# Attention steps in groups of four over three PSUM places, with queries and keys loaded at other points

**Profiler page.** The page is one execution under the profiler, slowest core; times in us unless marked ns, Lnnn a source line. Parts: engine busy times, 40 slices in busy tenths (PEclk is TensorE's granted clock), DMA queues, the critical chain, the costliest instruction groups (busy, mean ns, idle before and its releaser), DMA issues.

```text
span 761.6 us, 9280 instructions; the slowest of 8 cores (756.6 to 761.6 us)
## 1 busy us (share of the span) xinstructions
PE 735.0 (97%) x3482; PEld 503.9 (66%) x3482; DVE 469.4 (62%) x526; ACT 327.6 (43%) x437; POOL 214.0 (28%) x145
## 2 busy tenths in 40 slices
PE   1899999999899999999999999999999999999998
PEld 0688888889555555555554688688888975555456
DVE  4865842026577887887877763874310566878682
ACT  0623533111455666556667520524321035655750
POOL 0122223000344444444444030150420023444500
PEclk9999999999999999999999999999999999999999
DMA  8288589756754666465625542177767389975622
GB/s 244 63 255 270 152 238 332 216 181 156 230 182 141 202 139 207 122 215 136 210 91 181 194 160 76 56 188 220 252 214 244 88 261 292 246 229 172 172 97 83
DMA packets 62237, 141.00 MB, mean 185 GB/s; under 512 B 10320, under 2 KB 28880, under 8 KB 60240
## 3 DMA queue, kind: packets, MB, share of 16 engines
q1 hardware_dynamic: 57584, 135.38, 58.8%
q0 software_dynamic: 2880, 4.87, 2.4%
q10 hardware_dynamic: 1728, 0.15, 0.2%
HBM read 105.47 MB, written 35.13 MB: 185 GB/s over the span
## 4 chain that ended last, share of the span: by engine, by line
PE 94%; DMA 3%; DVE 1%; issue 1%; SPq 0%; POOL 0%; ACT 0%; DVEq 0%; ACTq 0%; POOLq 0%
PE ps L724 17%; PE ps L652 15%; PE ps L654 15%; PE ps L653 15%; PE ps L692 10%; PE ps L711 9%; PE ps L714 9%; DMA R<-r_scratch 2%; PE ps L804 2%; DMA attn<-in_x 2%; PE ps L738 1%; PE ps L772 0%; PE ps L811 0%; DVE images L1285 0%; SPq L421 0%
## 5 line engine op out<-in xcount | busy, mean ns | idle before, releaser
L1136 DVE TENSOR_REDUCE nmax<-ps 128x1 f32<-128x1024 f32 x144 | 175.9, 1224 | 135.4 <-PE ps L692 135.2
L965 ACT ACTIVATE R_float<-ps 128x1024 f32<-128x1024 f32 x144 | 142.2, 1023 | 123.6 <-PE ps L714 123.5
L652 PE MATMUL ps<-R 128*128 128x512 f32 (+1 forms) x456 | 168.0, 368 | 2.3 <-DVE R L1292 2.3
L654 PE MATMUL ps<-R 128*128 128x512 f32 (+1 forms) x456 | 167.2, 367 | 0.0
L653 PE MATMUL ps<-R 128*128 128x512 f32 (+1 forms) x456 | 167.0, 366 | 0.0
L724 PE MATMUL ps<-R_float,images 128*64 128x512 f32 x576 | 139.0, 604 | 0.0
L652 PEld LDWEIGHTS ps<-R 128*128 128x128 f32 x456 | 85.7, 188 | 22.6 <-issue 7.8
L1425 POOL TENSOR_TENSOR accs<-accs,R_float 128x1024 f32<-128x1024 f32 x32 | 76.7, 2396 | 82.9 <-DVE accs L1155 82.9
L692 PE MATMUL ps<-Kmax,R 128*128 128x512 f32 x288 | 96.7, 418 | 0.0
L711 PE MATMUL ps<-R 128*128 128x512 f32 x288 | 92.7, 403 | 4.0 <-DMA R<-r_scratch 4.0
L653 PEld LDWEIGHTS ps<-R 128*128 128x128 f32 x456 | 85.7, 188 | 14.9
(11 more groups left out here) (74 smaller groups left out, 782.8 us busy)
## 6 DMA issues: line engine op xcount, KB each, us to landing
wraw<-in_wqkv SPq DMA_DIRECT2D x18, 768.0 KB, 7.7
R<-r_scratch SPq DMA_DIRECT2D x54, 256.0 KB, 4.6
k_scratch<-R SPq DMA_DIRECT2D x12, 1024.0 KB, 5.9
R<-k_scratch SPq DMA_DIRECT2D x24, 512.0 KB, 6.7
R<-q_scratch SPq DMA_DIRECT2D x18, 512.0 KB, 5.7
R<-q_scratch SPq DMA_DIRECT2D x32, 256.0 KB, 4.1
q_scratch<-R SPq DMA_DIRECT2D x12, 512.0 KB, 8.9
r_scratch<-R SPq DMA_DIRECT2D x24, 256.0 KB, 6.4
```

Of the source, the lines that this page charges most:

```text
L652: pe.matmul(out, a[0], b[0], start=first, stop=False)
L654: return pe.matmul(out, a[1], b[0], start=False, stop=last)
L965: act.activation(probs[u], D(u % 2), ACT.Exp, scale=SCALE).then_inc(probs_ready, 1)
L1136: dve.tensor_reduce(nmax[:, n % 2, j:j + 1], D(1) if spare and j % 2 else D(2), AX_X, ALU.max, negate=True).then_inc(max_taken, 1)
```

**Starting point.**

- time, median of 3 (lowest to highest): 764.87 us (764.47 to 765.87)
- profiled execution: its own time / span of the slowest core: 763.38 / 761.6 us
- spans of the 8 cores: 756.6 to 761.6 us
- PE busy: 735.0 us, 97%
- DVE busy: 469.4 us, 62%
- ACT busy: 327.6 us, 43%
- POOL busy: 214.0 us, 28%
- chain that ended last: PE 94%, DMA 3%, DVE 1%
- maxima: DVE L1136, x144: 1224 ns each
- exponentials: ACT L965, x144: 1023 ns each
- weight load ahead of a maximum (PEld L692): 188 ns
- values: PE L724, x576: 604 ns each, 139.0 us

**Task.**

```python
qkv = x @ Wqkv                       # (B, S, 3, 12, 64), S = 1024; layer 1 adds a bias
rel_h = jnp.einsum('bhwc,hkc->bhwk', r_q, Rh)
rel_w = jnp.einsum('bhwc,wkc->bhwk', r_q, Rw)
bias = rel_h[..., :, None] + rel_w[..., None, :]
scores = scale * jnp.einsum('bqc,bkc->bqk', q, k) + bias
attn = jax.nn.softmax(scores, axis=-1)
out = jnp.einsum('bqk,bkc->bqc', attn, v)
x = x + (out @ Wproj + bproj)
```

**Modification.** TensorE works in groups of four steps (in twos in the first half of a layer's first pass). A group fills eight tiles in three PSUM pairs, in the order maximum, scores, scores, maximum, scores, maximum, scores, maximum, each behind its own wait, and then takes the values of four steps. In the last two passes, where maxima run out, the scores use all three pairs. The accumulators of odd and even steps change places from pass to pass. The other engines' orders are written out by pass. The maxima's queries are issued behind the landing of the row, the second pair's queries, codes and keys are loaded while V is computed, and the last QKV chunk is split into another slot and later on ScalarE; in the first pass the second set gets one copy of its channels by DMA and three by ScalarE, and bias rows are issued at other points. In the diff the first `first_pass` and `middle_pass` are those of ScalarE, the second `middle_pass` is that of VectorE.

```diff
+GROUP = 4
+FULL_MAX, FULL_SCORE, BARE_SCORE = (2, 2, 1, 0), (0, 1, 0, 2), (0, 1, 2, 0)
+COPIES = ((0, 1), (0, 2), (2, 3))
...
-    return {PAIR_CHUNKS[0]: "left", PAIR_CHUNKS[1]: "right", QKV_CHUNKS - 1: 0}.get(j, j % 2)
+    return {PAIR_CHUNKS[0]: "left", PAIR_CHUNKS[1]: "right", QKV_CHUNKS - 1: 4}.get(j, j % 2)
...
+def groups_of(n):
+    return ((0, 2), (2, 2), (4, GROUP)) if n == 0 else ((0, GROUP), (4, GROUP))
+def score_pair(l, n, u):
+    k = STEPS * n + u - AHEAD
+    if k < GROUP:
+        return u % 2
+    return (FULL_SCORE if k // STEPS + 2 < PASSES[l] else BARE_SCORE)[k % GROUP]
+def max_pair(l, n, j):
+    k = STEPS * (n - 2) + j + LATE
+    if k < 0:
+        return 1 if j % 2 else 2
+    if k < GROUP:
+        return 2
+    return FULL_MAX[k % GROUP]
...
             def during_pass(l, n):
-                p, g = place_of(l, n)
-                last = n + 1 >= PASSES[l]
-                if n > 0 and not last:
-                    sp.wait_ge(sc_done, steps_before(l, n))
-                    load_channels(l, n + 1)
-                    load_q2(l, n + 1)
-                keys = g == 0 and p + 1 < PAIRS
+                p, g = place_of(l, n + 3)
+                if n + 2 < PASSES[l]:
+                    sp.wait_ge(sc_done, steps_before(l, n) + SET + 1)
+                    load_channels(l, n + 2)
+                wait_for_row(sp, l, n + 1)
+                if n + 3 < PASSES[l]:
+                    sp.wait_ge(max_done, steps_before(l, n + 2))
+                    load_qm(l, n + 3)
+                    if g == 0:
+                        load_km(2 * p)
+                        sp.wait_ge(max_done, steps_before(l, n + 2) + STEPS // 2)
+                        load_km(2 * p + 1)
+                sp.wait_ge(sc_done, steps_before(l, n + 1))
+                if n + 2 < PASSES[l]:
+                    load_q2(l, n + 2)
+                p, g = place_of(l, n + 1)
+                keys = g == 0 and 0 < p < PAIRS - 1
                 if keys and l > 0:
                     load_keys(p + 1)
-                if n > 0 and not last:
+                if n + 2 < PASSES[l]:
                     for i in range(2):
-                        load_set_part(l, n + 1, i)
+                        load_set_part(l, n + 2, i)
                 if keys and l == 0:
                     load_keys(p + 1)
-                next_max_ops(l, n + 3)
...
+                sp.wait_ge(mt_done, 2 * CT * (l + 1))
+                load_q2(l, 1)
+                load_score_codes(1)
+                load_keys(1)
...
                 sp.wait_ge(v_dead, CT * l + 4)
+                load_channels(l, 1)
+                sp.wait_ge(max_done, steps_before(l, 1) + STEPS // 2)
+                load_km(3 if l == 0 else 5)
+                sp.wait_ge(bias_loaded[0][1], 16 * use_of(l, 0))
                 for i in range(2):
                     load_set_part(l, 1, i)
-                sp.wait_ge(v_dead, CT * (l + 1))
-                load_q2(l, 1)
-                load_score_codes(1)
-                sp.wait_ge(bias_loaded[0][1], 16 * use_of(l, 0))
-                if l == 0:
-                    sp.wait_ge(max_done, steps_before(l, 1) + STEPS // 2)
-                    load_km(3)
-                else:
-                    sp.wait_ge(max_done, steps_before(l, 1) + STEPS // 2)
-                    load_km(5)
                 for n in range(PASSES[l] - 1):
...
-            def two_steps(l, n, u):
+                max_tile(l, n + (1 if u < LATE else 2), (u - LATE) % STEPS)
+            def two_steps(l, n, u, taken_before):
+                pe.wait_ge(max_taken, taken_before)
                 max_ahead(l, n, u)
+                scores_ahead(l, n, u, guarded=True)
+                scores_ahead(l, n, u + 1, guarded=True)
+                pe.wait_ge(max_taken, taken_before + 1)
+                max_ahead(l, n, u + 1)
+            def four_steps(l, n, u, taken_before, exps_before):
+                pe.wait_ge(probs_ready, exps_before)
+                if n == 0:
+                    pe.wait_ge(max_taken, taken_before)
+                max_ahead(l, n, u)
+                pe.wait_ge(max_taken, taken_before)
                 scores_ahead(l, n, u)
                 scores_ahead(l, n, u + 1)
+                pe.wait_ge(max_taken, taken_before + 1)
                 max_ahead(l, n, u + 1)
+                pe.wait_ge(probs_ready, exps_before + 1)
+                scores_ahead(l, n, u + 2)
+                pe.wait_ge(probs_ready, exps_before + 2)
+                max_ahead(l, n, u + 2)
+                pe.wait_ge(max_taken, taken_before + 2)
+                scores_ahead(l, n, u + 3)
+                pe.wait_ge(probs_ready, exps_before + 3)
+                max_ahead(l, n, u + 3)
+            def bare_steps(l, n, u, exps_before):
+                last_max = n + 1 < PASSES[l] and u == 0
+                taken = steps_before(l, PASSES[l])
+                pe.wait_ge(probs_ready, exps_before)
+                if last_max:
+                    max_ahead(l, n, u)
+                pe.wait_ge(max_taken, taken - 1 if last_max else taken)
+                scores_ahead(l, n, u)
+                scores_ahead(l, n, u + 1)
+                if last_max:
+                    pe.wait_ge(max_taken, taken)
+                scores_ahead(l, n, u + 2)
+                if n + 1 < PASSES[l] or u == 0:
+                    pe.wait_ge(probs_ready, exps_before + 1)
+                scores_ahead(l, n, u + 3)
+            def group(l, n, u, size):
+                taken_before = steps_before(l, n + 1) + STEPS - LATE + u
+                exps_before = steps_before(l, n) + u + AHEAD
+                if size == 2:
+                    two_steps(l, n, u, taken_before)
+                elif n + 2 < PASSES[l]:
+                    four_steps(l, n, u, taken_before, exps_before)
+                else:
+                    bare_steps(l, n, u, exps_before)
                 if u == 0 and n > 0:
                     sums(l, n - 1)
-                values(l, n, u)
-                values(l, n, u + 1)
+                for v in range(u, u + size):
+                    values(l, n, v)
...
+            def first_pass(l):
+                exps_ahead(l, 0, 0)
+                spread_max(l, 1)
+                exps_ahead(l, 0, 1)
+                copies_for(l, 1)
+                next_row(l, 1)
+                exps_ahead(l, 0, 2)
+                exps_ahead(l, 0, 3)
+                for u in range(4, STEPS):
+                    exps_ahead(l, 0, u)
+                copies_for(l, 2)
...
+            def middle_pass(l, n):
+                take_out(l, n - 1)
+                exps_ahead(l, n, 0)
+                exps_ahead(l, n, 1)
+                spread_max(l, n + 1)
+                exps_ahead(l, n, 2)
+                next_row(l, n + 1)
+                exps_ahead(l, n, 3)
+                join_inverse(l, n - 1)
+                copies_for(l, n + 2, range(1))
+                for u in range(4, STEPS):
+                    exps_ahead(l, n, u)
+                copies_for(l, n + 2, range(1, SET - 1))
...
-                    if m > 2:
+                    if m in (3, 4):
                         w_high(l, m + 3)
                     key_high(l, m)
+                for i in range(2):
+                    act.wait_ge(stage_stored[i], stored_after(l, last_of_stage(i)))
+                w_high(l, QKV_CHUNKS - 1)
...
+            def middle_pass(l, n):
+                max_ahead(l, n, 0)
+                max_ahead(l, n, 1)
+                turn_row(l, n + 1)
+                add(l, n, 3)
+                max_ahead(l, n, 2)
+                max_ahead(l, n, 3)
+                turn_sums(l, n - 1, QUARTER)
+                invert(l, n - 1, QUARTER)
+                add(l, n, 5)
+                max_ahead(l, n, 4)
+                dve.wait_ge(inverse_joined, joins_before(l, n))
+                spread_inverse(l, n - 1)
+                max_ahead(l, n, 5)
+                add(l, n, 7)
+                max_ahead(l, n, 6)
+                max_ahead(l, n, 7)
+                normalise(l, n - 1)
+                add_accumulators(l, n)
...
+            def first_bias_rows(l, n):
+                pool.wait_ge(sc_done, steps_before(l, n) + 2)
+                load_bias_rows(pool, l, n, 2, bias_loaded[n % 2][0])
```

More of the change, by code:

```diff
@@ L115, in copies_before @@
 def copies_before(l, n):
-    return (SET - 1) * ((PASSES[0] - 2) * l + n - 2)
+    return (SET - 1) * ((PASSES[0] - 1) * l + n - 1)
 def use_of(l, n):
@@ L217, in two_layers, with acc_odd, acc_even @@
         accs = sb("accs", [P, 2, S])
-        acc, acc_even = accs[:, 0, :], accs[:, 1, :]
+        def acc_odd(l, n):
+            return accs[:, (PASSES[0] * l + n) % 2, :]
+        def acc_even(l, n):
+            return accs[:, (PASSES[0] * l + n + 1) % 2, :]
         row_table = accs[:, :, :].rearrange("p u s -> p (u s)").rearrange("p (a n) -> p a n", n=2 * HW)
@@ L491, in load_set_part @@
                 dst = ring.bitcast(F32)[:, SET * e:SET * (e + 1), :]
-                if n > 1:
+                if n > 0:
```

(162 more changed lines are left out.)

38 lines of the change are left out of this document (11 added, 27 removed).

**Outcome.** Slower: a run takes 0.69% more time than it did.

| | before | after |
|---|---|---|
| time, median of 10 runs each | 764.79 us | 771.8 us |
| ratio after / before | | 1.0069, 95% interval 1.0052 to 1.0087 |
| spans of the 8 cores in the profiled execution | 756.6 to 761.6 us | 753.0 to 766.0 us |
| profiled execution: own time / span of the slowest core | 763.38 / 761.6 us | 767.82 / 766.0 us |

The change makes the kernel 0.7% slower, some 5 us; the ratio leaves out executions in which one die ran slower as a whole, which the median of 771.8 us has in it. The cores of the changed kernel no longer keep together. The best is 3.6 us faster than the best of before, the worst 4.4 us slower than the worst, and the time is that of the worst.

What follows compares the result with a forecast made beforehand. The prediction took TensorE to bound the attention stage and summed 764.9 - 8.6 (groups of four) + 2.6 (new wait) - 2.5 (layer starts) + 1 (layer ends) = 757.4 us, range 751.0 to 764.0.

Steps and rivals of the forecast that it cites:

- TensorE bounds the attention: Attention stage: TensorE is busy 97% of the span, and the chain of waits there is matmuls alone.
- values to scores is the dear change: TensorE in attention: going from values back to scores costs about 0.22 us, with 0.05 allowed for the other end.
- 8.6 us from groups of four: TensorE in attention: groups of four remove about 22 changes in layer 0 and 10 in layer 1, at most 0.27 us each.
- 2.6 us for a new wait: A group's fourth scores wait for VectorE to read the second maximum: 0.1 us lost in each of 26 groups with maxima.
- The other end of the values: TensorE, the other end of the values: 0.05 us allowed beyond the 0.22 us from values back to scores.
- the moved loads cost nothing past the start of a layer: Second pair's keys, codes and queries load during V, away from bias rows; no loss charged to middle passes' loads.
- 2.5 us gained: Start of each layer's attention: 2.5 gained of 5.6 us, made of 4.0 us bias-row waits and some 1.6 us lost clock.
- The range: Whole kernel: 751.0 to 764.0 us; faster by over 0.2% 0.77, within 0.2% 0.09, slower 0.14.
- The strongest way to a slower kernel: Three or four fills per group wait for places, 26 x 0.5 us; first pass waits 2 us more per layer; about 767 us.
- The 1 us charged to the ends of the layers: Ends of the layers: conversions come later, charged as 1 us lost.

**Why the prediction was wrong.**

The forecast was 757.4 us, 7.5 us under before; the kernel came out 0.7%, some 5 us, over before.

**That TensorE bounds the attention and that values to scores is the dear change: right.** The chain of waits before shows 0.67 us for the first matmul pair after values and 0.45 for the same pair later, and one such change in four steps instead of two gives 9.50 us for four steps instead of 9.67. The Trainium skill, TensorEngine Tiling (Array Packing), section Key Properties, says that a change of the tiling mode drains TensorE. By that rule fewer changes are a gain, and the trace agrees: the values work in halves of the array, the scores on all of it, and 0.22 us is lost at the border. What the 0.22 us consist of no run parts.

**8.6 us from groups of four less 2.6 us for a new wait, 6.0 us net: right in kind, somewhat small.** With the keys' traffic cut, groups of four and their orders took 754.0 us, and groups of two with their own orders 762.3: 8.3 us, in which groups and orders are not parted. The groups' own rows give 7.5 us: 0.17 us in each of the 26 groups with maxima and 0.38 us in each of the 8 without (7.46 us against 7.84). The new wait was there, where it was forecast: the fourth scores of a group waited for the second maximum and lost 0.17 us against 0.1 forecast. The other end of the values gave back 0.16 us against 0.05 forecast. The changes from values to scores that go away are 34 and not 32 (72 blocks of value matmuls become 38).

**That the moved loads cost nothing past the start of a layer: this is the step that failed.** The prediction counted the loads by what leaves the start of each layer, 2.5 us gained, and held the middle passes to be matmuls alone. It never asked when each transfer of a middle pass is issued and who waits for it first. In every second pass of layer 0 the queue of SyncE sends 1.5 MB of keys and behind them the 256 KB of channels of a later pass, which ScalarE copies. Two things moved there. The channels now go out 1.6 us behind the last keys (235.23 us) and landed 8.1 to 9.9 us later on the slowest core; before, they went out 3.6 us behind them (248.20), landed 5.2 us later, the longest of layer 0 on the slowest core, and were asked for 0.7 us after that. And ScalarE now copies them ahead of exponentials that TensorE needs, and asks 5.4 us after their issue. It stood 3.77 us in that copy on the slowest core, TensorE 2.05 us behind it, and then part of the next microseconds ran at 1.2 instead of 2.4 GHz.

**The main cause of the measured 0.7% is that small transfers on which ScalarE and TensorE wait now land late, next to the loads of the keys.** With the keys of four pairs cut to an eighth of their columns and nothing else changed, the kernel took 753.3 us, 1.5% under before, the channels' loads landed after 3.0 us in the median instead of 6.1 (layer 0, one core), and TensorE waited for nothing between 210 and 400 us on any core. So the late landings around the keys cost 16 to 17 us by the ratios (1.0069 against 0.9852), and they ate a gain of 11 us.

In layer 0 two other remedies show the two sides of it. With ScalarE's copy moved behind the exponentials the kernel was at 764.2 us, and with the keys in full, but at another time, at 764.1 us, each 5 to 6 us better than the change. The scores' waits for exponentials fell from 6.2 us on the slowest core to at most 0.8 and 1.5 us on any core. Layer 0's attention, 225.8 to 235.4 us on the eight cores of the changed kernel, took 223.6 to 227.9 us and 223.3 to 226.2 us, against 223.4 to 224.1 with the keys cut: there it is for the most part the time of the keys that costs, and not their bytes. What is left in these two kernels is mostly waits for bias rows in layer 1, up to 3.7 us each, where keys are loaded in every pass and stayed where they were; its attention took up to 116.6 and 114.4 us, against 106.7 with the keys cut. That the keys cause the waits of layer 1 rests on the cut keys alone, and whether another place for them would do is open.

The Trainium skill, DMA: Bandwidth & Descriptors, section Issuing engines are not separate DMA queues, says that transfers started by any engine end up on the same 16 DMA engines and interleave. By that rule GpSimd's bias rows and SyncE's loads can disturb each other, and the trace is in line with it: bias rows issued by GpSimd at 270.41 us landed 7.85 us later, against 3.9 us in the median, while SyncE issued four loads for the scores from 272.15 on and keys from 275.32 to 277.68. The keys went out only 4.9 us after the bias rows, so this row alone does not put the delay on them. No run parts waiting behind the keys in SyncE's queue from sharing the engines with them.

**The range took the cores for alike.** The forecast added the rows of one core, and the time is that of the worst of eight. With the keys cut, where the score and maximum matmuls wait 1.7 to 2.2 us in all, the cores span 748.6 to 750.8 us. Waits that hang on when a transfer lands differ: 753.0 to 766.0 us in the changed kernel. Its best cores lie under the forecast of 757.4 us, and the worst above the range.

**The strongest way to a slower kernel named the wrong wait.** It had TensorE wait three or four times in a group for its PSUM places, 0.5 us a group. Only the one wait of 0.17 us is there. Its 767 us lie near the measured time by luck, and its own terms, 13 us for the waits and 2 us more in each layer, put into the sum make 764.9 - 8.6 + 13 + 4 - 2.5 + 1 = 771.8 us.

**At the start of each layer** the two waits of 4.0 us in all (slowest core) became four of 1.7 us in all in the changed kernel, and the granted clock stayed whole from 190 to 210 us, at the start of layer 0's attention (0.62 for 4 us before). That is 2.3 us of waits and 1.6 us of clock, 3.9 against 2.5 forecast: too small, in the right direction. The 1 us charged to the ends of the layers was not isolated and stays open.

**What to carry to other kernels.**

When a change closes gaps on the bounding engine, list for each transfer of the steady state its issue, its landing and the first instruction that needs it, before and after, and look for a large load that now stands closer in front of a small one. An engine that works in order should not meet a copy that hangs on a transfer ahead of work that the bounding engine needs. On many cores, price a wait for a transfer by its worst landing and not by its median, since the slowest core sets the time.

**What the runs showed that was not expected.**

On one core the same 256 KB transfer of channels landed 2.8 to 4.5 us after its issue in passes without keys, and 8.1 to 9.9 us after it with 1.5 MB of keys issued just ahead of it. A wait of 2 us on a TensorE that had been all but fully busy for 40 us was followed by a stretch of 5 us with a granted clock of 0.77. A group with waits of 0.43 and 2.11 us took 13.9 us where a like one took 9.5, 4.4 us more for 2.5 us of waits. After waits of 1.28 and 1.21 us (278 and 290 us) the granted clock stayed at 1.00.

VectorE's additions into the accumulators grew when GpSimd added at the same time. The row of the kernel after (busy, mean ns; idle before):

```profile
L1259 DVE TENSOR_TENSOR accs<-accs,R_float 128x1024 f32<-128x1024 f32 x32 | 52.9, 1652 | 13.0 <-ACT R_float L1038 13.0
```

A lone addition took 1.22 us, as before the change; the one that overlapped GpSimd's took 1.88 us. In the rows of the changed kernel around 240 us this cost TensorE nothing: VectorE still stood idle for 0.64 us before the next maximum.
